# Attention over two halves of the queries, and two experts of the second layer in token halves

## The edit

The attention runs through all eight pairs for queries 0 to 255 (16 steps in all: eight of the first half, eight of the second). The output projection, residual, layer norm, turning and router of the first half's tokens are put between the steps of the second half. Of the second expert layer, the first two experts (7 and 6, whose weights are resident) become four units of half the tokens: both for tokens 0 to 255, then both for tokens 256 to 511; the other six stay whole. The first unit's gate and up products stand right behind the turning of the last attention outputs, and what the second half's tokens still need (division, projection, norm, router, softmax of the router) stands between the products of the four units. The idle matmuls (`keep_clock`) between attention and second layer are dropped. The expert weights' rows are broadcast for each half on its own. Buffers move: the row banks are handed out by one list for all uses, `h_buf` and `s_buf` have their own memory, and the exponentials lie in a triangle part and a rectangle part. The diff below is cut to its core; `first` logits are those of queries 0 to 255, `old` and `own` those of queries 256 to 511 against keys 0 to 255 and 256 to 511. A chunk's products are as before, with the unit's columns in place of all 512.

```diff
-    EXPERTS = list(range(NE)) + list(range(NE - 1, -1, -1))
-    TURNS = len(EXPERTS)
-    RESIDENT = (NE, NE + 1)
+    FULL, HALVES = slice(0, TOK), (slice(0, 2 * P), slice(2 * P, TOK))
+    UNITS = [(e, FULL) for e in range(NE)]
+    UNITS += [(e, cols) for cols in HALVES for e in (NE - 1, NE - 2)]
+    UNITS += [(e, FULL) for e in range(NE - 3, -1, -1)]
+    TURNS = len(UNITS)
+    BEGIN, END = (0, NE), (NE, TURNS)
+    HALVED = range(NE, NE + 4)
+    RESIDENT = HALVED
+    OPENING = (0, NE, NE + 2)
+    CLOSING = (NE - 1, TURNS - 1)
...
+            for k in range(NP + 3):
+                mask(k)
             root(2, 0)
+            for k in range(NP + 3, 2 * NP):
+                mask(k)
+            for f in range(FC):
+                low_part(NE, f)
             root(2, 1)
-            for n in range(NE, TURNS):
-                for f in range(FC):
-                    if not last_chunk(n, f):
-                        low_part(n, f)
+            for q in range((NE + 1) * FC, TURNS * FC):
+                if not last_chunk(*divmod(q, FC)):
+                    low_part(*divmod(q, FC))
...
-        FILLS = 6
-        TURNS_OF = ((0, 0), (1, 0), (2, 0), (0, 1), (3, 0), (1, 1), (4, 0), (2, 1),
-                    (5, 0), (3, 1), (6, 0), (4, 1), (7, 0), (5, 1), (6, 1), (7, 1))
...
+        STEPS = 2 * NP
+        def pair(s):
+            return s % NP
+        def fills_of(s):
+            return 2 if s < NP else 4
+        def filled_by(s):
+            return sum(fills_of(i) for i in range(s + 1))
+        POSITIONS = [(s, i) for s in range(STEPS) for i in range(fills_of(s))]
         FIRST_TURNS = 3
-        TURNED_AT = {(0, 1): (3, 4), (0, 3): (5,), (0, 5): (6,), (1, 1): (7, 8), (1, 3): (9, 10), (1, 5): (11, 12),
-                     (2, 0): (13,), (2, 2): (14,), (3, 0): (15,)}
-        TOGETHER = 2
-        EARLY = 14
+        EARLY = 8
+        TURNED_AT = {(0, 1): (3, 4), (1, 1): (5, 6), (2, 1): (7,), (3, 1): (8,), (4, 1): (9,), (5, 1): (10,), (6, 1): (11,),
+                     (7, 1): (12,), (8, 0): (13,), (9, 0): (14,), (10, 0): (15,)}
         T_BANKS = (2, 3, 0, 1)
-        TILES = (0, 1, 3, 2)
-        LOGITS = {divmod(FILLS * (p + 2) + 3 + 2 * g, FILLS): (p, g) for p in range(NP) for g in range(3)}
-        VALUES = {divmod(FILLS * (2 * g + 4) + 4 + 2 * i, FILLS): (g, jt)
-                  for g in range(NG - 1) for i, jt in enumerate(TILES)}
+        MAXIMA_AT = {(2, 1): 0, (4, 1): 1, (6, 1): 2, (8, 1): 3, **{(NP + 1 + p, 1): NP // 2 + p for p in range(NP - 1)}}
+        LOGITS = {(5, 0): ("first", 0), (5, 1): ("first", 1), (6, 1): ("first", 2), (7, 0): ("first", 3), (8, 2): ("first", 4),
+                  (8, 3): ("first", 5), (9, 2): ("first", 6), (9, 3): ("first", 7),
+                  **{(NP + 2 + p, 2): ("old", p) for p in range(NP - 2)}, **{(NP + 3 + p, 0): ("own", p) for p in range(NP - 3)}}
+        LAST_LOGITS = [("own", NP - 3), ("old", NP - 2), ("own", NP - 2), ("old", NP - 1), ("own", NP - 1)]
+        LOGIT_ORDER = [LOGITS[at] for at in POSITIONS if at in LOGITS] + LAST_LOGITS
+        FIRST_TILES, TILES = (0, 1), (0, 1, 3, 2)
+        VALUES = {(7, 1): ((0, 0), (0, 1)), (8, 1): ((1, 0), (1, 1)), (9, 1): ((2, 0), (2, 1)), (10, 1): ((3, 0), (3, 1)),
+                  **{(12 + 2 * g + i // 4, i % 4): ((NG + g, jt),) for g in range(2) for i, jt in zip((1, 3, 5, 6), TILES)}}
+        ASIDE = {(10, 1): "turn0", (11, 0): "turn1", (11, 3): "across", (12, 2): "out", (13, 3): "tokens", (14, 3): "router",
+                 (15, 1): "logits"}
+        LATE = ["row", "gate", "weights"]
...
+                if i == 1:
+                    sp.wait_ge(pv_done, 2 * NG)
                 for k in range(NE):
-                    e = EXPERTS[NE * layer + k]
-                    sp.dma_start(cwb[:, e, :], cw_dram[layer][e].partition_broadcast(P)).then_inc(cwb_ld[k], 16)
+                    e = NE - 1 - k if i else k
+                    sp.dma_start(cwb[:, e, cols], cw_dram[i][e].partition_broadcast(P)).then_inc(cwb_ld[k], 16)
...
+            def halved():
+                for q in range(HALVED[0] * FC, (HALVED[-1] + 1) * FC):
+                    n, f = divmod(q, FC)
+                    silu(n, f)
+                    if f < 2:
+                        for i in split_after(n, f):
+                            high_weights(n + 1, i)
+                    if q not in (HALVED[0] * FC, HALVED[2] * FC):
+                        high_part(*divmod(q - 1, FC))
+                    if (n, f) == (NE, 2):
+                        high_across(1)
+                    if (n, f) == (NE + 1, 3):
+                        high_part(n, f)
+                        high_tokens(1)
+                    if (n, f) == (NE + 2, 1):
+                        take_logits(2, router_bank(1), HALVES[1])
+                    if (n, f) == (NE + 2, 3):
+                        exponentials(2, slice(2, 4))
+                high_part(HALVED[-1], FC - 1)
+                high_weights(HALVED[-1] + 1, 2)
...
+            for kind, p in LAST_LOGITS[:1]:
+                exponential(kind, p)
+            exponentials(1, slice(0, 2))
+            for kind, p in LAST_LOGITS[1:]:
+                exponential(kind, p)
...
+            def halved():
+                first = HALVED[0]
+                late = slice(2, 4)
+                for n in HALVED:
+                    for f in range(FC):
+                        multiply(n, f)
+                        at = n - first, f
+                        if at == (0, 0):
+                            divide(1, 1)
+                        if at == (0, 2):
+                            low_across(1)
+                        if at == (1, 0):
+                            add_attention(1)
+                            moments(2, 1, x_new, 2 * NT)
+                        if at == (1, 2):
+                            normalise(2, (1,))
+                        if at == (1, 3):
+                            low_tokens(1)
+                        if at == (2, 0):
+                            weigh(first)
+                        if at == (2, 2):
+                            weigh(first + 1)
+                            shift_logits(2, late, logit_bank(1))
+                        if at == (2, 3):
+                            add(first + 1)
+                        if at == (3, 0):
+                            softmaxes(2, late)
+                        if at == (3, 1):
+                            expert_weights(late, half_cw[:, 1])
+                        if at == (3, 2):
+                            weight_rows(2, half_rows[:, 1, :], weight_bank(1))
+                        if n == HALVED[-1] and f in (2, 3):
+                            low_weights(n + 1, f - 2)
+                low_weights(HALVED[-1] + 1, 2)
...
+            def halved():
+                for q in range(HALVED[0] * FC + 3, (HALVED[-1] + 1) * FC):
+                    n, f = divmod(q, FC)
+                    if (n, f) == (NE + 2, 0):
+                        for i in range(LAG):
+                            down(NE + 1, FC - LAG + i)
+                        pe.wait_ge(xt_lo_done, 6)
+                    gate_up(n, f)
+                    if n != NE + 2 or f >= LAG:
+                        down(*divmod(q - LAG, FC))
+                    if (n, f) == (NE, 3):
+                        turn_across(1)
+                    if (n, f) == (NE + 1, 1):
+                        product_out(1)
+                    if (n, f) == (NE + 1, 3):
+                        turn_tokens(1)
+                    if (n, f) == (NE + 2, 0):
+                        router(2, router_bank(1), HALVES[1], 6)
+                    if (n, f) == (NE + 2, 2):
+                        turn_logits(2, logit_bank(1), (2, 3))
+                    if (n, f) == (NE + 3, 2):
+                        turn_weights(2, weight_bank(1), half_cw[:, 1])
...
+                if (s, i) == (10, 3):
+                    divide(0, 0)
+                if (s, i) == (11, 2):
+                    divide(1, 0)
+                if (s, i) == (12, 1):
+                    low_across(0)
+                if (s, i) == (13, 0):
+                    add_attention(0)
+                    moments(2, 0, x_new, NT + 2)
+                if (s, i) == (13, 2):
+                    normalise(2, (0,))
+                if (s, i) == (14, 1):
+                    low_tokens(0)
+                if (s, i) == (15, 3):
+                    shift_logits(1, slice(0, 2), logit_bank(0))
+            maxima_out(NP // 2 + NP - 1, filled())
+            softmaxes(1, slice(0, 2))
+            expert_weights(slice(0, 2), half_cw[:, 0])
+            weight_rows(1, half_rows[:, 0, :], weight_bank(0))
+            take_outputs(2 * NG - 2)
+            take_outputs(2 * NG - 1)
+            divide(0, 1)
+            halved()
...
+            logits(*LAST_LOGITS[0])
+            maxima(NP // 2 + NP - 1, next_bank("row")).then_inc(m_full, 1)
+            values(2 * NG - 2, TILES[0])
+            values(2 * NG - 2, TILES[1])
```

(159 more changed lines are left out.)

662 lines of the change are left out of this document (325 added, 337 removed).

## What the kernel has to compute

```python
# per core: x is 512 x 128, H = 16 heads of 8, E = 8 experts of 128 -> 512 -> 128
x = x + 0.5 * ffn(layernorm(x))
x = x + attention(layernorm(x))
x = x + 0.5 * ffn(layernorm(x))          # the same expert weights again

def attention(x):                        # causal, 16 heads
    q, k, v = split(x @ Wqkv + bqkv)
    logits = q @ k.T * 8**-0.5 + plucker_scale * (lines @ (lines @ J6.T).T)
    return softmax(causal(logits)) @ v @ Wout + bout

def ffn(x):                              # every expert sees every token
    cw = softmax(x @ w_router) * softmax(x @ w_gating / 0.1);  cw = cw / (sum(cw) + 1e-9)
    return sum_e cw[e] * ((silu(x @ w_gate[e]) * (x @ w_up[e])) @ w_down[e])
```

## The kernel as it stood

| | |
|---|---|
| time, median of 2 runs | 232.56 us (232.35 to 232.77) |
| the profiled execution: its time, its slowest core's span | 233.84 us, 232.1 us |
| spans of the eight cores | 229.0 to 232.1 us |
| busy: PE, DVE, ACT, POOL | 215.9, 173.3, 134.4, 118.4 us |
| row logits of the first pair begin | 102.11 us |
| last turning of attention outputs begins | 146.59 us |
| router products begin, last output work begins | 156.55, 228.41 us |

### One profiled run, no edit

One profiled execution on the slowest core, in us unless ns is written; L12 is line 12 of the kernel. 1 busy time (PEld: TensorE's weight loads), 2 busy tenths in 40 slices (PEclk: granted clock), 3 DMA queues, 4 the chain that ended last, 5 costly groups with the idle time before them and its releaser, 6 DMA issues.

```text
span 232.1 us, 3504 instructions; the slowest of 8 cores (229.0 to 232.1 us)
## 1 busy us (share of the span) xinstructions
PE 215.9 (93%) x1122; PEld 154.1 (66%) x1122; DVE 173.3 (75%) x431; ACT 134.4 (58%) x247; POOL 118.4 (51%) x135
## 2 busy tenths in 40 slices
PE   7797999999899978989999999989999999999993
PEld 2475787788677665956644544636778888888882
DVE  3559787998988966978896862471877789878662
ACT  2475766568367551685773767215376767676550
POOL 4242886889968622020052345020676588767750
PEclk9999999999999999999988999999999999999999
DMA  4990489741413400000000000000007850000001
GB/s 117 305 286 16 141 217 247 231 139 45 136 18 118 136 3 1 1 0 3 1 2 4 1 1 3 0 0 3 0 3 190 274 174 1 0 0 0 3 0 45
DMA packets 16386, 16.63 MB, mean 72 GB/s; under 512 B 1904, under 2 KB 10736, under 8 KB 16368
## 3 DMA queue, kind: packets, MB, share of 16 engines
q1 hardware_dynamic: 15808, 16.27, 23.7%
q10 hardware_dynamic: 560, 0.14, 0.3%
HBM read 16.07 MB, written 0.29 MB: 71 GB/s over the span
## 4 chain that ended last, share of the span: by engine, by line
PE 50%; DVE 22%; issue 10%; POOL 7%; ACT 6%; DMA 3%; SPq 0%; DVEq 0%; ACTq 0%; POOLq 0%
PE psum L1043 10%; PE psum L1044 10%; PE psum L1045 10%; DVE shared L806 7%; PE psum L1222 6%; PE psum L1262 4%; POOL qkt L455 4%; PE psum L1189 3%; ACT shared L569 3%; DMA w_raw<-in_L_ffn_w_up 3%; DVE w_lo L852 2%; PE psum L1239 2%; PE psum L1132 1%; DVE qkt L814 1%; DVE shared L841 1%
## 5 line engine op out<-in xcount | busy, mean ns | idle before, releaser
L455 POOL TENSOR_TENSOR qkt<-shared,qkt 128x512 fp32r<-128x512 f32 x62 | 88.8, 1434 | 47.5 <-ACT qkt L576 25.7
L806 DVE TENSOR_TENSOR shared<-psum,shared 128x512 f32<-128x512 f32 x62 | 42.6, 687 | 21.6 <-ACT shared L569 20.4
L1043 PE MATMUL psum<-xt_hi,w_hi 128*128 128x512 f32 x128 | 50.7, 396 | 2.6 <-DVE w_lo L852 2.0
L576 ACT CAST qkt<-shared 128x512 fp32r<-128x512 f32 x45 | 28.0, 623 | 40.0 <-DVE shared L806 40.0
L1044 PE MATMUL psum<-xt_lo,w_hi 128*128 128x512 f32 x128 | 50.7, 396 | 0.0
L1045 PE MATMUL psum<-xt_hi,w_lo 128*128 128x512 f32 x128 | 50.4, 394 | 0.0
L569 ACT ACTIVATE shared<-psum 128x512 f32<-128x512 f32 x62 | 36.8, 595 | 6.8 <-PE psum L1045 6.0
L852 DVE TENSOR_TENSOR w_lo<-w_raw,w_hi 128x512 fp32r<-128x512 f32 x39 | 34.0, 875 | 0.0
L1043 PEld LDWEIGHTS psum<-xt_hi,w_hi 128*128 128x128 f32 x128 | 24.0, 188 | 9.2 <-DVE w_lo L852 2.6
L1044 PEld LDWEIGHTS psum<-xt_lo,w_hi 128*128 128x128 f32 x128 | 24.2, 189 | 5.4
L1043 PE MATMUL psum<-qkt,w_hi 128*128 128x512 f32 (+1 forms) x66 | 26.7, 405 | 1.0 <-POOL qkt L455 0.9
(11 more groups left out here) (157 smaller groups left out, 285.6 us busy)
## 6 DMA issues: line engine op xcount, KB each, us to landing
shared<-cw_dram SPq DMA_DIRECT2D x16, 256.0 KB, 5.7
w_raw<-in_L_ffn_w_gate SPq DMA_DIRECT2D x14, 256.0 KB, 3.9
w_raw<-in_L_ffn_w_up SPq DMA_DIRECT2D x14, 256.0 KB, 4.5
w_raw<-in_L_ffn_w_down SPq DMA_DIRECT2D x14, 256.0 KB, 5.5
qkt<-mt SPq DMA_DIRECT2D x16, 2.0 KB
out<-x_sb SPq DMA_DIRECT2D x4, 64.0 KB, 1.6
shared<-in_L_attn_Wqkv SPq DMA_DIRECT2D x1, 192.0 KB, 3.5
bias<-in_L_attn_bqkv SPq DMA_DIRECT2D x1, 192.0 KB, 4.5
```

What stands on the lines that cost most here:

```text
L455: nc.gpsimd.tensor_tensor(h_lo[:, f, :], h_buf[:, f % 2, :], h_hi[:, f, :].bitcast(F32), ALU.subtract).then_inc(lo_done, 1)
L576: nc.scalar.copy(h_hi[:, f, :], h_buf[:, f % 2, :]).then_inc(hi_done, 1)
L806: nc.vector.tensor_tensor(h_buf[:, f % 2, :], U[buffer(n, f)], s_buf[:, f % 2, :], ALU.mult).then_inc(h_done, 1)
L1043: nc.tensor.matmul(o, a_hi, b_hi, start=start, stop=False)
```

## Measured

| | before | after |
|---|---|---|
| time, median | 233.34 us (10 runs) | 265.22 us (264.4 to 266.71, 11 runs) |
| span of the profiled core | 232.1 us | 262.6 us |
| spans of the eight cores | 229.0 to 232.1 us | 260.0 to 262.6 us |
| mean granted clock of the eight cores | 0.982 to 0.998 | 0.895 to 0.912 |
| busy PE, DVE, ACT, POOL | 215.9, 173.3, 134.4, 118.4 us | 233.2, 175.4, 142.2, 119.2 us |

What follows compares the result with a forecast made beforehand. It took TensorE, then VectorE, to bound the attention, and a serial chain of 10.7 us behind it. 232.56 - 11 + 5 + 5 gave about 231.5 us, 8 times in 10 between 226 and 238.

Steps and rivals of the forecast that it cites:

- the 11 forecast: Between attention and experts: most of the serial chain leaves the path, at most about 10 us, plus 1 us for first products' fill.
- the attention ends 5 us later: Attention's second half: the first half's chain, more but smaller logits and four more maxima transfers delay its end by 5 us.
- its way to 239 us: Half units: stops do not overlap, each holds TensorE 2 to 3 us, clock falls in gaps; 239 us; chance of slower 0.20.
- The four half units take as long as two experts: First two experts, split into four units of half the tokens: their products take the same time as two whole experts.
- stops of 5 us: Between the half units: projection, norm, token turning and two more table loads of 1.28 us stop engines, together 5 us.
- the smaller pieces at 1 us of gain: Start of the experts: the first products' fill, now in smaller pieces, was added as 1 us to the time freed.
- A term put at nothing: Later experts: the sum held no term for them; experts were said to keep TensorE full to the end.

## Afterwards

### Why the prediction was wrong

The kernel was forecast at 231.5 us, a difference inside 2%, and is slower by 13.8%. The main cause: **the first half's chain (turning, division, projection, norm, router), put between the steps of the attention's second half, makes the attention end 20 us later.** With this chain and the second half's moved behind the attention, the turning of outputs behind the last values begins at 150.75 us in the median of the cores, in place of 170.45; and with the first half's values also one step later, taking both chains out brings the time from 266.2 to 246.5 us.

- **What was seen rightly.** That a serial chain lies between the attention and the experts, that about 10 us of it can go, and that its work goes to engines that are already busy. The first product of the experts follows the last values within 0.95 us, where it was 11.3: a gain of 10.4 us, near the 11 forecast.

- **The term that failed most: "the attention ends 5 us later".** From its first row logits to the end of its last values it takes 69.5 us on the slowest core in place of 43.8, 25.7 more. The term was a sum of work, some 3 us of TensorE and 4 to 5 us of VectorE, and VectorE's part of it was sized rightly: up to the router's logits the first half's pieces take 4.9 us of it in the trace. Splitting the queries alone is no more than the forecast either: with both chains taken out, the stretch takes 47.2 us in the median of the cores, against 42.3 in the kernel before and 68.9 in the changed one. So some 5 us go to the split and some 20 to the chain between the steps, of which the forecast saw only the work. What it left out is where the pieces stand in the program order. A piece of the chain takes one of the three row banks that all row logits pass through in turn, and the bank comes back only when VectorE has come to that piece between its row maxima; until then TensorE has two banks, and then none. This is the first such place in the changed kernel, on TensorE:

```profile
126.15 0.66 PE L1550 MATMUL psum<-ident,prepared 128*128 128x128 f32 x4
126.74 0.50 PE L1495 MATMUL psum<-qkt 64*128 64x512 f32 x1
126.75 0.61 PE L1516 MATMUL psum<-qkt 64*128 64x256 f32 x3
...
129.23 0.41 PE L1495 MATMUL psum<-qkt 64*128 64x384 f32 x1 [1.75 <-DVE ao L1208]
```

and on VectorE:

```profile
127.27 0.69 DVE L1187 CUSTOM_DVE_ANT_0 junk<-psum,causal 128x512 bf16<-128x512 f32 x1 [1.77 <-PE psum L1495]
127.89 0.69 DVE L1187 CUSTOM_DVE_ANT_0 junk<-psum,causal 128x512 bf16<-128x512 f32 x1
...
128.50 0.25 DVE L1207 RECIPROCAL rec<-psum 128x16 f32<-128x16 f32 x1
128.79 0.29 DVE L1208 TENSOR_TENSOR ao<-psum,rec 128x128 f32<-128x128 f32 x1
129.67 0.56 DVE L1187 CUSTOM_DVE_ANT_0 junk<-psum,causal 128x384 bf16<-128x384 f32 x1 [0.59 <-PE psum L1495]
```

The outputs (`prepared`) are turned into a row bank at 126.15 us. VectorE reaches their division (L1207, L1208) only behind two more row maxima, at 128.50, and until 129.08 TensorE waits for that bank: 1.75 us idle. The next row maxima then wait for TensorE in turn. The waits of TensorE from 100 to 172 us repeat it for the other pieces (`x_sb` projected, `xt_lo` split, `route` shifted):

```profile
PE psum L1495 <- DVE ao L1208: 2.6, 2, 1.8
...
PE psum L1495 <- DVE x_sb L1220: 1.1, 1, 1.1
...
PE psum L1473 <- DVE route L933: 0.7, 1, 0.7
...
PE psum L1495 <- DVE xt_lo L914: 0.3, 1, 0.3
PE psum L1495 <- DVE xt_lo L908: 0.3, 1, 0.3
```

The listed waits are short, 5 us together, and the attention loses some 20. The clock takes a part of the rest, which the runs bound but don't split exactly.

- **The clock.** Behind that first gap the granted clock falls to 0.50, the lower of its two levels, 1.2 GHz, and stays there until about 167 us, while each further piece brings a further gap; sixteen products with the values take 1.94 us at 161.94 us where they took 0.86 at 125.36. The prediction named the clock only for the half units, in its way to 239 us, although the stretch of 120 to 130 us from which it took TensorE's share already had a clock of 0.83. TensorE's short waits for GpSimd's masks ahead of the fall (0.66 us each) don't start it: with the first half's values one step later the clock falls all the same and the kernel takes 266.2 us. But the clock alone isn't the cause: with idle matmuls in the gaps it stays at 1.00 from 120 to 180 us, and the outputs are still turned at 166.0 us in the median. The filler on the path is about 7 us of that, so without it the turning would begin between 159 and 166 us (an estimate from these two numbers): 4.5 to 11.5 us go to the clock, and 8 to 15 us to the holds and the chain's own work. Twice the filler put it at 172.35 us, 6.4 later for as much filler again, which speaks for the lower end of 159 to 166. Where in these bounds the truth lies stays open; no run gave the pieces banks of their own, and none moved only VectorE's part of them. Of the clock the Trainium skill says in "TensorE: Matmul & The Clock Gate", section "A second HAM failure mode: psum-queue depth-cycling", that a kernel that cycles through PSUM banks can idle between groups of matmuls often enough for the clock to swing between half and full speed. The trace agrees that gaps of this kind, at most 1.75 us, go with half speed; here it doesn't swing back, and stays at 0.50 from about 130 to 167 us.

- **"The four half units take as long as two experts", with stops of 5 us.** They take 30.1 us against 16.6, 13.5 more. The three largest stops on TensorE in them:

```profile
182.94 0.36 PE L1260 MATMUL psum<-qkt,w_hi 128*128 128x256 f32 x1 [1.82 <-POOL qkt L557]
...
196.95 0.39 PE L1260 MATMUL psum<-qkt,w_hi 128*128 128x256 f32 x1 [2.51 <-POOL qkt L557]
...
199.18 0.38 PE L1288 MATMUL psum<-ident,half_cw 128*16 128x128 f32 x1 [1.61 <-DVE half_cw L947]
```

The first waits for a low part that is late because VectorE is busy with the residual and the norm of the second half, the second for one that is late because ScalarE loads tables for the router's exponentials, the third for the softmax of the router: 5.9 us in these three alone. The forecast put all stops together at 5 us; they stand one behind the other, and the clock falls behind them, to 0.58 in 184 to 188 us and 0.50 in 200 to 208. Of the table loads:

```profile
191.97 1.28 ACT L664 ACT_TABLE_LOAD   x1
193.27 0.22 ACT L664 ACTIVATE route<-route 128x16 f32<-128x16 f32 x1
193.39 0.20 ACT L665 ACTIVATE route<-route 128x16 f32<-128x16 f32 x1
193.61 1.28 ACT L677 ACT_TABLE_LOAD   x1
194.90 0.38 ACT L677 ACTIVATE s_buf<-psum 128x256 f32<-128x256 f32 x1
```

Three microseconds pass between the last copy and the next silu, at 194.90. The Trainium skill, in "ScalarE: Activation LUTs", section "What ACT_TABLE_LOAD costs", measures about 1283 ns for the load, as here, and adds a drain of about 1380 ns; in this trace the exponential starts 1.30 us after the load's start and the silu 1.29 us, so no such drain shows.

With the second half's chain run ahead of the units instead of between them, the kernel took 266.59 us, and from the turning behind the last values to the third expert passed 31.9 us, against 30.9 with the interleaving and 28.0 in the kernel before (medians of the cores). So the interleaving hides 1 us, and the whole stretch that was to become some 6 us shorter became 3 us longer. Even units with nothing of the chain between them but the router's weights take 21.9 us, 5.3 more than two whole experts, with their first 3 us at half clock. A likely reason, which no run tests, is that smaller pieces leave less TensorE work under the same latencies of silu, product, high and low part. The prediction set the smaller pieces at 1 us of gain; their cost is a part of why the run with both chains out is still slower than the kernel before.

- **A term put at nothing.** From the third expert on the kernel was to run as before; it takes 2.0 us more, with the clock at 0.57 from 200 to 210 us, behind the last two of these stops.

- **The strongest way to the other side, 239 us,** described the half units well: the stops don't overlap, the three largest last 1.6 to 2.5 us each, and the clock falls in the gaps. Its 7.5 us beyond the forecast and the 5 us of stops in that make 12.5, and the units lost 13.5. It fell short of the measured 265 us because it added nothing to the attention.

### What to carry to other kernels

When work is moved into a stage of an in-order pipeline, sum not only its time but ask at each insertion which buffer it holds, which engine must give it back, and what stands ahead of that in this engine's order: here pieces with 4.9 us of VectorE's work cost some 20. In a ring of three banks that all row logits pass through, an item that is freed by another engine's detour stopped TensorE each time; moving such items out won the 20 us back, and a bank of their own is the other thing to try, which no run here did. And a stage that lives near TensorE's limit must be checked for the clock after every change that puts gaps in it; filler in the gaps kept the clock up here, but its own time on the same queue took most of the gain.

### What the runs showed of the hardware that was not expected

The granted clock stayed at 0.50 for some 37 us although TensorE was busy, by the modelled ends, for 88 to 94% of each ten microseconds at that clock; what is full at half speed looks like a busy engine in the profile, and only the clock column tells. In the kernel before it also fell once (0.57 in 120 to 124 us, directly behind a stretch of 3.64 busy of 4 us) and was back at 1.00 in the next four microseconds, with TensorE busy throughout. With 75 idle matmuls, 0.11 us apart, in its gaps the changed kernel kept 1.00 from 120 to 180 us.
